# Attention prologue with another order of its tiles, transposes and transfers, and query tile 11 rotated in iteration 0

**Trace summary.** The page is one execution under the profiler, slowest core; times in us unless marked ns, Lnnn a source line. Parts: engine busy times, 40 slices in busy tenths (PEclk is TensorE's granted clock), DMA queues, the critical chain, the costliest instruction groups (busy, mean ns, idle before and its releaser), DMA issues.

```text
span 514.3 us, 9874 instructions
## 1 busy us (share of the span) xinstructions
PE 460.4 (90%) x3986; PEld 261.1 (51%) x3986; DVE 365.1 (71%) x625; ACT 300.6 (58%) x301; POOL 287.0 (56%) x157
## 2 busy tenths in 40 slices
PE   1597898879699999999998999999869999989996
PEld 1466473334355665556555555565434444446552
DVE  5686435897557778777775887777648276799775
ACT  2725223430367877777786888888843532587642
POOL 5011001653379999999995778777850493336000
PEclk9898999999789999999999999999989999999999
DMA  8642226555301011111114222113429111000034
GB/s 343 224 154 92 83 62 214 182 187 165 111 3 46 30 43 53 44 54 53 53 36 140 104 104 102 50 60 103 130 81 368 59 43 41 0 2 3 1 149 182
DMA packets 21025, 50.84 MB, mean 99 GB/s; under 512 B 4848, under 2 KB 10096, under 8 KB 19696
## 3 DMA queue, kind: packets, MB, share of 16 engines
q1 hardware_dynamic: 19680, 41.70, 23.6%
q10 hardware_dynamic: 1296, 8.45, 4.7%
HBM read 40.57 MB, written 9.44 MB: 97 GB/s over the span
## 4 chain that ended last, share of the span: by engine, by line
PE 65%; DVE 17%; ACT 7%; POOL 4%; issue 4%; DMA 3%; SPq 0%; ACTq 0%; DVEq 0%; POOLq 0%
PE ps L1189 14%; PE ps L1323 12%; PE ps L1270 9%; PE ps L1251 7%; PE ps L1231 6%; PE ps L1457 5%; DVE stat L713 3%; PE ps L1253 3%; PE ps L1233 2%; PE ps L1217 2%; PE ps L1412 2%; DVE mt L776 2%; ACT s1reg L511 2%; DVE wo_reg L933 1%; PE ps L1397 1%
## 5 line engine op out<-in xcount | busy, mean ns | idle before, releaser
L776 DVE TENSOR_REDUCE mt<-ps 128x1 f32<-128x512 f32 (+3 forms) x176 | 108.2, 636 | 32.4 <-PE ps L1233 31.7
L511 ACT ACTIVATE s1reg<-ps 128x1280 f32<-128x1280 f32 x64 | 78.9, 1233 | 51.1 <-PE ps L1253 51.1
L1189 PE MATMUL ps<-xT,wqx 128*128 128x512 f16 x384 | 95.6, 380 | 6.1 <-DVE s1reg L767 6.1
L1323 PE MATMUL ps<-wo_reg,xT 128*128 128x512 f16 x384 | 92.9, 378 | 2.4 <-POOL xT L1109 2.4
L1231 PE MATMUL ps<-kreg,qstack 96*128 96x512 f16 (+3 forms) x256 | 67.1, 306 | 6.7 <-DVE mt L776 3.1
L1086 POOL TENSOR_TENSOR s1reg<-s1reg 128x512 f32<-128x512 f32 x12 | 17.2, 1436 | 84.8 <-DVE s1reg L767 84.8
L1251 PE MATMUL ps<-qstack,kreg 98*128 98x512 f16 (+3 forms) x256 | 59.1, 308 | 2.1 <-ACT s1reg L511 2.1
L1105 POOL TENSOR_TENSOR s1reg<-s1reg 128x1280 f16<-128x1280 f32 x19 | 49.7, 2621 | 15.1 <-ACT s1reg L517 15.1
L1189 PEld LDWEIGHTS ps<-xT,wqx 128*128 128x128 f16 x384 | 34.7, 98 | 39.9 <-issue 8.0
L1323 PEld LDWEIGHTS ps<-wo_reg,xT 128*128 128x128 f16 x384 | 35.3, 97 | 37.1 <-POOL xT L1109 2.7
L1105 POOL TENSOR_TENSOR wkv<-s1reg,wkv 128x1280 f16<-128x1280 f32 x18 | 47.2, 2629 | 9.1 <-ACT wkv L517 9.1
(11 more groups left out here) (128 smaller groups left out, 963.0 us busy)
## 6 DMA issues: line engine op xcount, KB each, us to landing
s1reg<-in_weights ACTq DMA_DIRECT2D x8, 1024.0 KB, 5.2
s1reg<-in_ctx SPq DMA_DIRECT2D x16, 512.0 KB, 4.4
qstack<-rope_scratch SPq DMA_DIRECT2D x48, 128.0 KB, 2.6
rope_scratch<-s1reg SPq DMA_DIRECT2D x40, 128.0 KB, 2.1
qstack<-in_x SPq DMA_DIRECT2D x8, 512.0 KB, 5.1
s1reg<-in_x SPq DMA_DIRECT2D x16, 256.0 KB, 3.2
out<-s1reg SPq DMA_DIRECT2D x7, 512.0 KB, 2.7
s1reg<-in_L_ffn_weight SPq DMA_DIRECT2D x5, 512.0 KB, 5.9
```

What stands on the lines that cost most here:

```text
L511: nc.scalar.activation(ebuf[:, j % 2, :], st_ps[:, 0:SCORES], ACT.Exp, scale=EXP_SCALE, bias=P_LOG_SCALE).then_inc(e_done, 1)
L776: nc.vector.reduce_max(mt[:, G % 2, heads[0]:heads[-1] + 1, qt:qt + 1], ps[:, 3 + n % 2, 0:w * len(heads)].rearrange("p (h n) -> p h n", n ...
L1189: last = mm(out_ap, w(ws, k), xT[:, xs, KT * b + k, :], start=(k == 0 and n == 0), stop=(k == KT - 1 and n == 2))
L1323: last = mm(ps[:, bank, :], xT[:, os, KT * b + k, t], wo_sb[:, ws, 4 * h:4 * h + 4, k, :], start=(k == 0 and n == 0), stop=(k == KT - 1 an ...
```

**Timings so far.**

| | us |
|---|---|
| median of 3 runs (lowest to highest) | 516.25 (514.63 to 518.33) |
| the profiled execution | 516.12 |
| its span in the profile | 514.3 |
| TensorE busy, of the span | 460.4 (90%) |
| VectorE busy | 365.1 (71%) |
| ScalarE busy | 300.6 (58%) |
| GpSimd busy | 287.0 (56%) |

**Reference program.**

```python
def attn(x, Wq, Wk, Wv, Wo):                     # x: 2 x 512 x 1024, after the layer norm
    q = (x @ Wq).reshape(b, t, 32, 32).transpose(0, 2, 1, 3)
    k = (x @ Wk).reshape(b, t, 8, 32).transpose(0, 2, 1, 3)
    v = (x @ Wv).reshape(b, t, 8, 32).transpose(0, 2, 1, 3)
    q = _apply_rope(q, cos, sin)
    k = _apply_rope(k, cos, sin)
    k_h = jnp.repeat(k, 4, axis=1)
    v_h = jnp.repeat(v, 4, axis=1)
    scores = jnp.einsum('bhqd,bhkd->bhqk', q, k_h) / math.sqrt(32)
    scores = jnp.where(causal, jnp.finfo(scores.dtype).min, scores)
    attn = jax.nn.softmax(scores, axis=-1)
    ctx = jnp.einsum('bhqk,bhkd->bhqd', attn, v_h)
    return ctx.transpose(0, 2, 1, 3).reshape(b, t, 1024) @ Wo

x = x + attn(_layernorm(x), Wq, Wk, Wv, Wo)
x = x + xattn(_layernorm(x), ctx_4096, ...)      # fake-quantised product
x = x + ffn(_layernorm(x), weight, bias)         # Q8.8 linear layer
```

**Change tried.** The order of work in the prologue is another on every engine. The value weights come first, between the transfers of x. TensorE interleaves transposes (now by half tiles) with value tiles 0 to 3, takes value tiles 4 to 7 later, among query projections and scores, and puts their results in banks 1 and 2. Keys wait for the second chunk of weights. SyncE's transfers stand in a list of their own, in which a load from scratch no longer follows the store of the same tile at once. Of the rotation of query tile 11 the three products on VectorE stay in the prologue; its sum and low part on GpSimd, its high part on ScalarE and its stores move to iteration 0 of the loop, and the first transposed scores of group 0 stand ahead of the last score unit. What is computed is the same.

```diff
--- before.py
+++ after.py
+        def v_bank(t):
+
+            return 4 + t % 2 if t < TT else 1 + t % 2
...
-            reg, tile = (wkv, 2 * c) if c < 2 else (wq_sb, 2 * (c - 2)) if c < 6 else (wo_sb, 2 * (c - 6))
+            reg, tile = (wkv, 2 * (1 - c)) if c < 2 else (wq_sb, 2 * (c - 2)) if c < 6 else (wo_sb, 2 * (c - 6))
...
-            for t in range(TT):
-                sp.dma_start(xin[:, t, :], x_tiles[:, t, :]).then_inc(xin_in[t], 16)
             for c in range(2):
+                for t in range(2 * c, 2 * c + 2):
+                    sp.dma_start(xin[:, t, :], x_tiles[:, t, :]).then_inc(xin_in[t], 16)
                 load_weight(sp, c)
             sp.dma_start(rope[:, :, :], rope_t.rearrange("s p t -> p s t")).then_inc(const_in, 16)
             sp.dma_start(halves[:, :, :], half_t.rearrange("s p t -> p s t")).then_inc(const_in, 16)
             for i, v in enumerate((s1, s2, z1, z2)):
                 sp.dma_start(qs[:, i:i + 1], v.rearrange("(a n) -> a n", a=1).broadcast_to([P, 1])).then_inc(par_in, 16)
-            for t in range(TT):
-
-                sp.wait_ge(xt_done, 2 * t + 2)
-                sp.dma_start(xin[:, t, :], x_tiles[:, TT + t, :]).then_inc(xin_in[t], 16)
+            def next_x(t):
+
+                sp.wait_ge(xt_done, 2 * (t - TT) + 2)
+                sp.dma_start(xin[:, t - TT, :], x_tiles[:, t, :]).then_inc(xin_in[t - TT], 16)
...
-            for n in range(4):
-                to_scratch(n)
-                k_stack(n)
-            for n in range(4, 10):
-                to_scratch(n)
-                q_stack(n)
...
+            next_x(4)
+            next_x(5)
+            next_x(6)
+            next_x(7)
+            to_scratch(0)
+            to_scratch(1)
+            to_scratch(2)
+            k_stack(0)
+            k_stack(1)
+            to_scratch(3)
+            k_stack(2)
+            to_scratch(4)
+            k_stack(3)
+            q_stack(4)
+            to_scratch(5)
+            to_scratch(6)
+            q_stack(5)
+            q_stack(6)
+            to_scratch(7)
+            to_scratch(8)
             maxima(0)
-            for n in range(10, 12):
-                to_scratch(n)
-                q_stack(n)
-            for G in range(NG - 1):
-                if 1 <= G <= KV:
+            to_scratch(9)
+            q_stack(7)
+            to_scratch(10)
+            maxima(1)
+            to_scratch(11)
+            q_stack(8)
+            q_stack(9)
+            q_stack(10)
+            q_stack(11)
+            for G in range(1, NG - 1):
+                if G <= KV:
                     to_scratch(G + 11)
                 maxima(G + 1)
-                if 1 <= G <= KV:
+                if G <= KV:
                     sp.wait_ge(st_done, HG * G)
                     q_stack(G + 11)
...
+            def exp_table():
+                act.wait_ge(ident_in, 16)
+                nc.scalar.activation(peak[:, 0:1], ident[:, 0:1], ACT.Exp)
...
             rstd(0)
+            weight_high(0)
             normalise(0)
             normalise(1)
+            xt_high(0, 0)
+            xt_high(0, 1)
             rstd(1)
+            xt_high(1, 0)
+            xt_high(1, 1)
             normalise(2)
             normalise(3)
-            xt_high(0)
-            xt_high(1)
-            weight_high(0)
-            xt_high(2)
-            xt_high(3)
+            xt_high(2, 0)
+            xt_high(2, 1)
+            v_high(0)
             weight_high(1)
+            rstd(2)
+            xt_high(3, 0)
+            xt_high(3, 1)
             next_weight(0)
-            next_weight(1)
-            rstd(2)
             normalise(4)
             normalise(5)
-            rope_high(0)
+            xt_high(4, 0)
+            v_high(1)
+            v_high(2)
+            xt_high(4, 1)
+            next_weight(1)
+            weight_high(2)
             rstd(3)
+            xt_high(5, 0)
+            xt_high(5, 1)
             normalise(6)
             normalise(7)
+            xt_high(6, 0)
+            weight_high(3)
+            xt_high(6, 1)
+            v_high(3)
+            next_weight(2)
+            xt_high(7, 0)
+            xt_high(7, 1)
+            rope_high(0)
             rope_high(1)
-            for t in range(TT):
-                v_high(t)
-                xt_high(TT + t)
-            for n in range(2, 4):
-                weight_high(n)
-                next_weight(n)
-                if n == 2:
-                    rope_high(n)
-                for t in range(2 * n, 2 * n + 2):
-                    v_high(t)
+            weight_high(4)
+            next_weight(3)
+            next_weight(4)
+            rope_high(2)
             rope_high(3)
-            for c in range(4, 6):
-                weight_high(c)
-                next_weight(c)
-            for n in range(4, 10):
-                if n + 2 < NCH:
-                    weight_high(n + 2)
-                rope_high(n)
-                next_weight(n + 2)
+            weight_high(5)
+            rope_high(4)
+            weight_high(6)
+            next_weight(5)
+            exp_table()
+            v_high(4)
+            rope_high(5)
+            weight_high(7)
+            rope_high(6)
+            next_weight(6)
+            next_weight(7)
+            weight_high(8)
+            rope_high(7)
+            weight_high(9)
+            rope_high(8)
+            v_high(5)
+            rope_high(9)
+            v_high(6)
+            v_high(7)
+            rope_high(10)
...
-            rope_high(10)
-            rope_high(11)
...
-                if 1 <= G <= KV:
+                if G <= KV:
                     rope_high(G + 11)
...
+            def stats_in(t):
+                dve.wait_ge(xin_in[t % TT], 16 * (t // TT + 1))
+                stats(t, xin[:, t % TT, :])
+
             nc.vector.memset(ones_h[:, :], 1.0)
-            xt_low(0)
-            xt_low(1)
+            stats_in(0)
+            stats_in(1)
+            variance(0)
+            inverse(0, X_SCALE)
+            stats_in(2)
+            stats_in(3)
             weight_low(0)
-            xt_low(2)
-            xt_low(3)
+            xt_low(0, 0)
+            variance(1)
+            xt_low(0, 1)
+            inverse(1, X_SCALE)
+            xt_low(1, 0)
+            stats_in(4)
+            xt_low(1, 1)
+            stats_in(5)
+            xt_low(2, 0)
+            variance(2)
+            xt_low(2, 1)
+            v_low(0)
+            inverse(2, X_SCALE)
+            xt_low(3, 0)
+            xt_low(3, 1)
             weight_low(1)
-            norms(2)
+            stats_in(6)
+            v_low(1)
+            stats_in(7)
+            variance(3)
+            xt_low(4, 0)
+            inverse(3, X_SCALE)
+            xt_low(4, 1)
+            xt_low(5, 0)
+            xt_low(5, 1)
+            weight_low(2)
             dve.wait_ge(const_in, 32)
             rotate_b(0)
-            norms(3)
+            xt_low(6, 0)
+            xt_low(6, 1)
+            xt_low(7, 0)
+            xt_low(7, 1)
+            scalars()
             rotate_b(1)
-            for t in range(TT):
-                v_low(t)
-                xt_low(TT + t)
-            for n in range(2, 4):
-                weight_low(n)
-                rotate_b(n)
-                for t in range(2 * n, 2 * n + 2):
-                    v_low(t)
+            weight_low(3)
+            rotate_b(2)
             weight_low(4)
+            rotate_b(3)
+            rotate_b(4)
             weight_low(5)
-            scalars()
-            for n in range(4, 11):
-                for i in FIRST_SCORES.get((n, 0), ()) + FIRST_SCORES.get((n, 1), ()):
-                    scores_max(i)
-                rotate_b(n)
-                if n + 2 < NCH:
-                    weight_low(n + 2)
+            v_low(2)
+            v_low(3)
+            rotate_b(5)
+            v_low(4)
+            rotate_b(6)
+            scores_max(0)
+            scores_max(1)
+            scores_max(2)
+            weight_low(6)
+            scores_max(3)
+            weight_low(7)
+            scores_max(4)
+            scores_max(5)
+            rotate_b(7)
+            scores_max(6)
+            scores_max(7)
+            weight_low(8)
+            scores_max(8)
+            scores_max(9)
+            rotate_b(8)
+            scores_max(10)
+            scores_max(11)
+            rotate_b(9)
+            v_low(5)
             split_max(0)
+            rotate_b(10)
+            v_low(6)
+            scores_max(12)
+            weight_low(9)
+            scores_max(13)
+            v_low(7)
             rotate_b(11)
-            for i in FIRST_SCORES[(11, 1)]:
-                scores_max(i)
+            scores_max(14)
+            scores_max(15)
...
-            for n in range(12):
+            for n in range(11):
                 rotated_b(n)
...
-                if 1 <= G <= KV:
+                if G <= KV:
                     rotated_sum(G + 11)
                 p_low(G, 0)
```

(174 more changed lines are left out.)

**After the run.** Run time went down by 4.3%.

The kernel after takes 494.06 us (median of 4 runs, 492.81 to 495.63) against 516.21 us (4 runs); the ratio is 0.957, with an interval of 0.953 to 0.961. The profiled execution took 493.96 us, its span is 492.1 us.

A forecast was written before the change was run, and what follows sets the result against it. TensorE was taken to bound all behind the prologue, so the prologue's 11.4 us gain, less some 1 us for tile 11's rotation, reaches the end: 516.25 - 10.5 = 505.75; predicted 505.5 us, range 498 to 512.

The forecast's parts named there:

- That TensorE has the most work in the prologue and that its waits hang on order: Prologue: TensorE has the most work but 33.3 us idle; 22 us of these are waits that depend on order.
- That 22 of the 33.3 idle us would remain: Prologue up to the first transposed scores: about 22 of TensorE's 33.3 idle us were expected to remain.
- The 11 us before the first normalised tile: Start of the prologue: 11.0 idle us of TensorE stay, as that tile needs its transfer, statistics and scaling.
- waits of 2.5, 6.1 and 2.36 us: Behind the last transposed half: TensorE's waits for first stack, rotations and last maxima go for the most part.
- It booked 11.4: End of the prologue: the first transposed scores start at 124 us, 11.4 us sooner.
- forecast at 48 us: Front of the prologue, paced by VectorE: the last transposed half comes at 48 instead of 55 us.
- forecast at 76 us (124 less 48): Rear of the prologue: last transposed half at 48 us, first transposed scores at 124 us.
- only as a danger: New list of transfers: stores held behind a wait, VectorE's maxima behind rotations; two extra 6 us stops would give 518 us.
- That the end of tile 11's rotation costs 1 us in iteration 0: Loop iteration 0, ScalarE and GpSimd: the moved end of the rotation takes back some 1 us of the gain.

The follow-up runs named there:

- the new front alone: Kernel before with the new order on every engine up to the last split transposed half, tile 11 rotated in the prologue: 500.05 us, ratio 0.969.
- the new rear alone: Kernel before with the new order and new list of transfers only behind the last split transposed half: 504.04 us, ratio 0.978.

**Why the direction was right and the size wrong.**

The kernel became faster, as forecast, but by 22.15 us and not by 10.75. The main cause is TensorE's idle time in the prologue, which the new order fills with products that were already there. Between the start and the first transposed scores TensorE was idle for 33.3 us before and for 14.6 us after (21.6 to 13.5 in the front, 11.7 to 1.1 in the rear); the first transposed scores moved from 135.38 to 112.99 us, and what follows them took 378.92 us before and 379.11 us after. With the new front alone the kernel took 500.05 us, with the new rear alone 504.04 us, against 515.50 us.

- **That TensorE has the most work in the prologue and that its waits hang on order: right.** With every instruction kept and only value tiles 4 to 7, with their high and low parts (and the low parts of tiles 2 and 3), back behind the keys, the kernel took 499.56 us, 5.5 more than the kernel after.
- **That 22 of the 33.3 idle us would remain: wrong, and the step that failed.** 14.6 remained. The 11 us before the first normalised tile stayed, as forecast (11.9). For the other 11 the forecast had no row, and its own terms don't leave them: it had the last transposed half split 7 us sooner, and waits of 2.5, 6.1 and 2.36 us, all behind that half, gone for the most part, up to 18 us together. It booked 11.4. Measured were 10.9 us ahead of that half and 11.5 behind it, and of TensorE's waits past the first tile 2.7 us were left ahead of the first transposed scores (1.6 for the first split half, 1.1 for the first stack).
- **The front (up to the last split half), forecast at 48 us, ended at 44.20.** It was 55.09 before. The forecast had VectorE set TensorE's pace there. VectorE's work hardly changed (37.32 us before, 36.24 after), but it was packed into 82% of the stretch instead of 68%, and TensorE's waits past the first tile fell from 10.6 to 1.6 us. The traces show the two lists stopping each other instead. With value tiles 0 to 3 behind the first key tile, VectorE's statistics and splits otherwise in the new order, TensorE waited 6.47 us for weights, VectorE stopped for 6.67 us on a value tile, the front took 54.9 us and the whole kernel 507.23 us. A value tile needs one transposed tile and one chunk of weights, a key tile four and, in the new order of weights, two chunks; that is why the value tiles can start at 17 us. The order of the weights, the transposes by halves and VectorE's new list were not tried apart.
- **The rear (from there to the first transposed scores), forecast at 76 us (124 less 48), took 68.79.** It was 80.29 before. The forecast named the right waits and took off too little: those of 6.1 us for rotations went in full, the stack's 2.5 us became 1.1, and the 2.36 us for maxima went from ahead of the first transposed scores, with 1.62 us of such a wait now behind them. The new list of transfers stood in the forecast only as a danger, and it was a gain. With each load again right behind its store the kernel took 498.24 us, some 4 us more: the stores of the first query tile stood behind a load that waits and started at 74.70 instead of 67.21 us, and TensorE waited 5.2 instead of 1.1 us for the first stack.
- **That the end of tile 11's rotation costs 1 us in iteration 0: wrong.** With it back in the prologue the kernel took 497.21 us, some 3 us more than the 494.06 of the kernel after. ScalarE's first exponential then stands behind GpSimd's sum and starts 3.98 us behind the first transposed scores, not 1.05, and TensorE waits 1.6 us for it; the part behind the first transposed scores took 380.24 us, and 379.11 with the end of the rotation in iteration 0. How much of the 3 us this is, is not shown, since in that run one store also landed later (the wait for the first stack was 3.3 instead of 1.1 us) and the spread of the two kernels' times overlaps.
- **A load of ScalarE's table was overlooked.** 1.28 us stood between the first transposed scores and the first exponential before; the new list draws it into an idle stretch at 67 us. TensorE's wait of 1.8 us for that exponential is gone, and the 1.62 us wait for maxima took about as much back, which would explain why the part from the first transposed scores on came out even (378.92 and 379.11 us). No run took either out alone.
- **TensorE's busy time was taken as fixed.** It fell by 3.7 us ahead of the first transposed scores. One score unit that now comes later is a part of it. Another is pace: the 64 transposes took 11.5 us before and 9.5 after; 16 of them took 3.37 us behind a wait before, and 1.91 without one after. The granted clock averaged 0.94 in the front before and 1.00 after, but it isn't the whole account, since one value tile of 24 matmuls took 4.62 us after, at a granted clock of 1.00, where the next took 2.78:

```profile
18.26 3.37 PE L1179 MATMUL ps<-ident,qstack 128*128 128x128 f32 x16 [3.59 <-DVE xT L744]
```

```profile
17.16 4.62 PE L1298 MATMUL ps<-wkv,xT 128*128 128x256 f16 x24 [1.57 <-DVE xT L784]
...
28.61 1.91 PE L1263 MATMUL ps<-ident,qstack 128*128 128x128 f32 x16
```

The first line is of the kernel before, the others of the kernel after.

**What to carry to other kernels.**

Where one engine has the most work in a stage but is idle for a quarter of it, count each idle piece and ask for each what would remain of it in the new order, with a row for what remains, and add the pieces up; this forecast named waits whose sum was well above the gain that it booked. Look for work that needs the fewest inputs (here a product on one tile of rows) and put it where the lists wait for each other, and keep some small independent work for the gap before a result comes back through memory. In a queue's own list, look for a load that waits and for a store behind it that is ready and that the critical path needs, and at the first use of a function on ScalarE for the table load in front of it.

**What the runs showed of the hardware.**

**The granted clock can fall behind a wait of a few us.** These are stretches of 2 us around the first scores of the kernel with tile 11's rotation in the prologue, where TensorE had waited 3.3 us (length, then busy us of PE, PEld, DVE, ACT, POOL; clock, DMA):

```profile
76.00:78.00 2.00, 0.04 (x1) 0.00 (x0) 0.00 (x0) 1.90 (x2) 0.97 (x2) 1.00 0.50 158
78.00:80.00 2.00, 0.63 (x3) 0.38 (x4) 0.00 (x0) 0.00 (x0) 1.13 (x1) 0.51 0.71 236
80.00:82.00 2.00, 2.00 (x7) 0.73 (x6) 1.29 (x2) 0.00 (x0) 0.00 (x0) 0.50 0.63 200
82.00:84.00 2.00, 2.00 (x6) 0.76 (x5) 0.00 (x0) 0.00 (x0) 0.00 (x0) 0.50 0.95 258
```

and one of the kernel after, where the wait at the same place was 1.1 us:

```profile
78.00:80.00 2.00, 2.00 (x12) 0.93 (x11) 1.26 (x2) 0.00 (x0) 1.15 (x1) 1.00 0.20 66
```

A stretch at 0.50 (1.2 GHz) ran 6 or 7 matmuls in 2 us, one at 1.00 (2.4 GHz) 12. The fall isn't certain: before, waits of 2.30 and 3.27 us were followed by products at full speed (5.34 us for 24). The Trainium skill, "TensorE: Matmul & The Clock Gate", Part 1, has 1.2 GHz for an idle or cold array and 2.4 GHz for a busy one; the windows above agree.

**Matmuls can also be slow where the granted clock reads 1.00.** The value tile of 4.62 us above is one case. With the old front and the new rear, the first key tile of 24 matmuls took 7.29 us behind a wait of 0.83 us and the next 5.34 us, with a granted clock of 1.00 in every 2 us from 22 to 30 us. No run shows the cause.

**A sum on GpSimd and a weight split on VectorE slow each other down where they overlap.** Timeline of the kernel before, and then of the kernel after:

```profile
92.09 2.29 DVE L750 SCALAR_TENSOR_TENSOR wo_reg<-s1reg,wo_reg 128x2048 f16<-128x2048 f32 x1
92.20 3.31 POOL L1086 TENSOR_TENSOR s1reg<-s1reg 128x512 f32<-128x512 f32 x1 [11.49 <-DVE s1reg L767]
```

```profile
54.20 1.27 POOL L1171 TENSOR_TENSOR s1reg<-s1reg 128x512 f32<-128x512 f32 x1 [0.44 <-DVE s1reg L807]
54.35 3.26 DVE L790 SCALAR_TENSOR_TENSOR wqx<-s1reg,wqx 128x2048 f16<-128x2048 f32 x1 [0.30 <-ACT wqx L464]
```

The rotation's sum on GpSimd takes 1.27 us when it starts first and VectorE's weight split then 3.26 us; when the split starts first it takes 2.29 us and the sum 3.31. Each time the later one is longer, by about what is left of the other: 2.04 us where 2.18 of the split were left, 0.97 us where 1.12 of the sum were left. The Trainium skill, "GPSIMD Engine Reference", Specifications, has GpSimd contend for its memory interfaces with VectorE instructions that read two inputs there, as this split does; the rows agree. No run here tells this cause from another.

**A store to memory can land late.** The store of tile 4's low part landed after 5.88 us in the kernel after and after 8.08 us in one with the same instructions up to there, where the median of all 40 such stores of the kernel after is 2.2 us; the DMA engines were busy for 0.89 and 0.86 of the 10 us from 60 us on, so the load on them may be why the stores are late, but it doesn't explain the difference between the two. The Trainium skill, "DMA: Bandwidth & Descriptors", Latency and other measured facts, has the access latency of memory at 0.2 us on average and 2 us under high load; the landings here fit the direction and are longer.
